# Third norm turned ahead of the last turned values, and the gate-up units moved one place up, in a fused conditioning and attention kernel

### What is the reference?

```
x = rmsnorm(tokens);  x = x * (1 + 0.1 tanh(scale)) + shift
q, k, v = split(x @ qkv_w.T);  rope on q and k
tokens = tokens + attention(q, k, v) @ out_w.T            # self-attention, 16 heads of 16
query = rmsnorm(tokens);  src = rmsnorm(seq_tokens)
update = attention(query @ wq.T, src @ wk.T, src @ wv.T) @ mha_out_w.T   # cross-attention
tokens = tokens + sigmoid([tokens, update] @ gate_w.T) * update
h = rmsnorm(tokens)                                       # the third norm, X3
g, val = split(h @ gu_w.T)                                # gate-up, 8 units of 128 + 128 columns
out = tokens + (silu(g) * val) @ down_w.T
```

### What does the change do?

Only TensorE's program is changed. In the self-attention of a sample with another one behind it, the turn of X3 goes between the matmuls of the last values and the turn of these values; it stood at the start of the border. In the border, gate-up unit 0 goes ahead of the turn of O; unit 1 goes to where unit 0 was, between the turn of O and its projection; unit 2 to where unit 1 was, ahead of the turn of tok1; unit 3 to where unit 2 was, ahead of the projection of the query. Unit 4 stays behind that projection, now alone. The waits go with the units whose banks need them. The other engines' programs and orders stay.

```diff
                             keys_and_values(n, 1, (3,)).then_inc(kv_ps, 1)
+                        if where == "last values" and tail:
+                            turn(5, X3, X3T_ps, ready=(X3_ok, b))
                         if (where, g) == ("second pair", 3):
                             pe.wait_ge(src_in, at(n, 16, 32))
                             turn(SRC_BANK, src, srcT_ps)
...
                     b = n - 1
+                    pe.wait_ge(kv_ok, at(n, 2, 2))
                     if tail:
-                        turn(5, X3, X3T_ps, ready=(X3_ok, b))
+                        pe.wait_ge(fold_ok, 2)
+                        gate_up(b, 0, GU_BANKS[0])
                     pe.wait_ge(O_ok, at(n, NG, 4))
                     turn(4, O, OT_ps)
                     if not tail:
                         keep_clock(0, 1)
-                    pe.wait_ge(kv_ok, at(n, 2, 2))
                     if tail:
-                        pe.wait_ge(fold_ok, 2)
-                        gate_up(b, 0, GU_BANKS[0])
+                        gate_up(b, 1, GU_BANKS[1])
                     pe.wait_ge(OT_ok, at(n, 2, 1))
                     for tt in range(NT):
                         project(OUT_BANKS[tt], 0, tt, OT, w_out, 0, L).then_inc(att_ps, 1)
                     if not tail:
                         keep_clock(0, 1)
+                    pe.wait_ge(srcT_ok, n + 2)
                     if tail:
-                        gate_up(b, 1, GU_BANKS[1])
+                        gate_up(b, 2, GU_BANKS[2])
                     turn(5, tok1, tok1T_ps, ready=(tok1_ok, n))
                     if not tail:
                         keep_clock(0, 1)
-                    pe.wait_ge(srcT_ok, n + 2)
                     if tail:
-                        gate_up(b, 2, GU_BANKS[2])
+                        gate_up(b, 3, GU_BANKS[3])
                     pe.wait_ge(tok1T_ok, n + 1)
                     for tt in range(NT):
                         project(QUERY_BANKS[tt], 0, tt, tok1T, w_min, 0, L).then_inc(cq_ps, 1)
                     if tail:
-                        gate_up(b, 3, GU_BANKS[3])
                         pe.wait_ge(hid_ok, at(b, MT, 1))
```

### Where does the old version spend its time?

One profiled execution on the slowest core, in us unless ns is written; L12 is line 12 of the kernel. 1 busy time (PEld: TensorE's weight loads), 2 busy tenths in 40 slices (PEclk: granted clock), 3 DMA queues, 4 the chain that ended last, 5 costly groups with the idle time before them and its releaser, 6 DMA issues.

```text
span 1630.6 us, 34224 instructions
## 1 busy us (share of the span) xinstructions
PE 1556.0 (95%) x12266; PEld 1103.6 (68%) x12266; DVE 1192.0 (73%) x2881; ACT 849.9 (52%) x1597; POOL 285.7 (18%) x463
## 2 busy tenths in 40 slices
PE   7999998999999999999999999999999999999988
PEld 6677766566666666666666666666666666666666
DVE  6799977777676767676767677767676777767653
ACT  5788863445454545454545454545445454545452
POOL 4677842101010101010101010101010000001010
PEclk9999999999999999999999999999999999999999
DMA  8344432201010101010101010101010101010100
GB/s 274 144 191 182 191 157 97 63 16 45 24 46 23 45 13 54 10 58 10 58 10 51 16 51 16 51 14 54 6 61 6 61 6 61 6 61 6 61 1 13
DMA packets 39714, 94.35 MB, mean 58 GB/s; under 512 B 4928, under 2 KB 20704, under 8 KB 39424
## 3 DMA queue, kind: packets, MB, share of 16 engines
q1 hardware_dynamic: 37152, 86.59, 15.4%
q0 software_dynamic: 2176, 7.22, 1.2%
q10 hardware_dynamic: 352, 0.09, 0.0%
HBM read 56.14 MB, written 37.75 MB: 58 GB/s over the span
## 4 chain that ended last, share of the span: by engine, by line
PE 69%; ACT 10%; DVE 4%; issue 2%; ACTq 0%; POOL 0%; DVEq 0%; POOLq 0%
PE bank L1299 17%; PE bank L1374 14%; PE bank L1279 13%; ACT Pt L1097 8%; PE bank L1385 6%; PE bank L1294 4%; PE bank L1393 4%; PE bank L1363 2%; PE bank L1322 2%; PE bank L1354 2%; PE bank L1288 2%; PE bank L1272 2%; ACT QKT L1085 1%; DVE dead L1677 1%; ACT th L1157 0%
## 5 line engine op out<-in xcount | busy, mean ns | idle before, releaser
L1097 ACT ACTIVATE Pt<-bank 128x1024 f32<-128x1024 f32 x256 | 262.0, 1024 | 229.4 <-PE bank L1299 229.4
L1299 PE MATMUL bank<-QKT 32*128 32x256 f32 x2048 | 289.9, 400 | 20.8 <-ACT Pt L1097 1.6
L1294 PE MATMUL bank<-QKT 32*128 32x256 f32 x2048 | 269.8, 400 | 2.5 <-ACT QKT L1085 2.5
L1299 PEld LDWEIGHTS bank<-QKT 32*128 32x128 f32 x2048 | 175.3, 184 | 141.9 <-ACT Pt L1097 66.8
L1374 PE MATMUL bank<-X3T,w_gu 128*128 128x256 f32 x1024 | 251.2, 384 | 0.7 <-ACT X3T L1150 0.7
L1374 PEld LDWEIGHTS bank<-X3T,w_gu 128*128 128x128 f32 x1024 | 186.4, 191 | 28.1 <-DVE VP L1743 4.6
L1767 DVE TENSOR_REDUCE QS<-bank 128x4 f32<-128x1024 f32 x128 | 155.2, 1223 | 52.5 <-PE bank L1294 50.9
L1767 DVE TENSOR_REDUCE QX<-bank 128x4 f32<-128x1024 f32 x128 | 153.8, 1221 | 47.6 <-PE bank L1294 46.8
L1011 POOL TENSOR_TENSOR rstd<-mse,mhalf 128x1 f32<-128x1 f32 x32 | 18.9, 606 | 906.9 <-DVE mse L1830 906.9
L1294 PEld LDWEIGHTS bank<-QKT 32*128 32x128 f32 x2048 | 165.1, 184 | 16.8 <-issue 10.4
L1090 ACT ACTIVATE QKT<-bank 128x256 f32<-128x256 f32 x128 | 49.1, 384 | 238.6 <-PE bank L1322 238.6
(11 more groups left out here) (272 smaller groups left out, 2750.1 us busy)
## 6 DMA issues: line engine op xcount, KB each, us to landing
o<-stored SPq DMA_DIRECT2D x68, 512.0 KB, 3.3
stored<-o SPq DMA_DIRECT2D x64, 512.0 KB, 2.6
src<-in_fside SPq DMA_DIRECT2D x17, 256.0 KB, 2.7
X<-in_x SPq DMA_DIRECT2D x16, 256.0 KB, 6.3
out_dram<-res SPq DMA_DIRECT2D x15, 256.0 KB, 2.2
qrow<-in_cond SPq DMA_DIRECT2D x17, 128.0 KB, 3.4
w_gu<-in_gu_wT POOLq DMA_DIRECT2D x1, 2048.0 KB, 12.9
w_down<-in_down_wT POOLq DMA_DIRECT2D x1, 1024.0 KB, 14.3
```

Source lines behind the costliest of these rows:

```text
L1097: nc.scalar.activation(Pt[:, g % 2, 2 * pair:2 * pair + 2].rearrange("p j t c -> p (j t c)"), psum[:, 4 * 512:6 * 512], ACT.Exp).then_inc( ...
L1294: return nc.tensor.matmul(ps[j][:, qt * C:(qt + 1) * C], QKT[j * HP:(j + 1) * HP, g, qt * P:(qt + 1) * P], QKT[j * HP:(j + 1) * HP, g, C:2 ...
L1299: return nc.tensor.matmul(ps[4 + j % 2][:, kt * C:(kt + 1) * C], QKT[j * HP:(j + 1) * HP, g, C + kt * P:C + (kt + 1) * P], QKT[j * HP:(j + ...
```

### How fast was the old version?

| what | value |
| --- | --- |
| median of 3 runs | 1633.54 us |
| the profiled execution, its time and its span | 1632.55 us, 1630.6 us |
| TensorE busy | 1556.0 us, 95% of the span |
| VectorE busy | 1192.0 us, 73% |
| ScalarE busy | 849.9 us, 52% |
| GpSimd busy | 285.7 us, 18% |
| TensorE waiting for Oh (the values' copy), by the waits | 7.4 us in 15 waits |
| TensorE waiting for O, by the waits | 5.2 us in 17 waits |

### What did the forecast say?

TensorE was taken to bound the pipeline, each border's loss adding to the end 15 times. The first cross scores start about 1.35 us later, times 15 is 20 us: 1653 us predicted, between 1644 and 1659.

### Did it help?

The kernel now needs 1.5% more time.

The changed kernel took 1657.41 us, the median of 4 runs (1656.33 to 1658.46), beside 1633.05 us before on the same chip: a ratio of 1.015, 95% interval 1.0132 to 1.0167, slower by 24.4 us, or 1.62 us for each of the 15 borders. The profiled execution has a span of 1655.1 us where it was 1630.6.

What follows compares the result with a forecast made beforehand.

Steps and rivals of the forecast that it cites:

- TensorE alone would gain little: In a border, gate-up unit 0 starts at about 877.7 instead of 878.4; TensorE alone gains some 0.2 us a border.
- the later projection hands its delay on through VectorE and ScalarE: In a border, VectorE's fixed program and ScalarE's copies pass the projection of O's delay to the cross scores, about 1.35 us.
- The step where slack was ruled out: `gated` of unit 2 ended at 891.10, ScalarE's unit 4 started at 891.20: no slack for a later X.
- the start of the projection: Projection of O, behind two units (1.73 us each) and the turn of O (0.43): 881.6 instead of 880.18, about 1.4 later.
- The 0.06 us of slack granted behind it: X was to end at about 891.65 instead of 890.24, the first cross scores to start about 1.35 us later.
- The strongest way to the other side: VectorE and ScalarE have slack for the delay, only TensorE's 0.2 us a border counts: 1630 us; no separate chance given.

### Why was the prediction right, and 4 us short?

**The main cause.** The change starts the projection of O 1.58 us later in each of the 15 borders, and VectorE's fixed order puts the next sample's normalising, and so X, behind that projection: X started 1.59 us later, and the first cross scores, which hang on it, 1.58. With the normalising alone moved ahead of the tok1 additions, and TensorE's changed order untouched, the kernel took 1633.88 us in place of 1657.41, as much as the kernel before (1634.21). In that run X came earlier in two ways: it started 0.51 us earlier than in the changed kernel, and its scalings, no longer beside an addition of GpSimd, took 0.60 us in place of 1.61.

**That TensorE alone would gain little (0.2 us a border) was right.** It came to the turn of X 15.68 us after the start of the last values, where it had started that turn at 15.82: 0.14 us of gain. The wait of 0.49 us for Oh was filled, but X3T could only be copied behind Oh and srcT (the turned source tokens of the cross-attention), and 0.63 us of waiting for it came instead. With the turn of X3 moved alone the kernel took 1633.71 us, no difference.

**That the later projection hands its delay on through VectorE and ScalarE was right.** With the units moved up alone, and the turn of X3 and unit 0 left in their places, the kernel took 1661.49 us, all of the loss. The step where slack was ruled out held too: ScalarE's unit 4 now waits for `gated` of unit 2, and X's 1.59 us reach the first cross scores as 1.58. With a third buffer for th and val, which cuts this link, the kernel took 1648.14 us: about 10 of the 24 us came by this way, the rest by the wait for X itself.

**The size was short.** The prediction moved the projection by 1.4 us and the first scores by 1.35, 20 us in all; both measured 1.58, 23.7 us in all by the trace and 24.4 by the runs. The mis-sized term is the start of the projection: unit 0 started 2.63 us after the last values, not 2.54, and its eight matmuls, the first behind a wait, took 1.81 us to the next group where 1.73 were counted; that is the 0.17 us missing there. The 0.06 us of slack granted behind it (X 1.41 us later, the first scores 1.35) was not there either.

**The strongest way to the other side**, slack in that chain and 1630 us, did not come. Even when the chain was given slack, by the earlier normalising, the changed order took 1633.88 us: TensorE came to the turn of X 0.15 us earlier than in the kernel before, and lost it again in the wait for QKT (0.38 us, before 0.16).

### What carries over to other kernels?

Before an idle gap of the busiest engine is filled by moving work ahead of something, ask who waits for what is pushed back: here 0.74 us of idle time in a border were covered, and 1.58 us were lost because a product for VectorE came later. An engine with much idle time can still have none to spare at one place of its fixed order; the row to look for is one whose idle time already ends on the instruction that is to move (1.94 us on the projection of O). Then a step that does not need that product should stand ahead of the wait, not behind it.

### What did the runs show of the hardware?

The same two instructions of VectorE took very different times beside an addition of GpSimd and away from it. X's two scalings took 1.61 us in the changed kernel, where they started 0.07 us behind GpSimd's addition for tok0b (1.27 us), and 0.60 us where they ran after that addition had ended; single ones have a median of 352 ns and a longest of 1352 in the changed kernel. The normalising's two took 1.89 us beside GpSimd's addition for tok2b and 0.88 us moved away from it. When the normalising had moved away, the small scaling for the query stood beside that addition instead, and took 0.72 us in place of 0.16. Not every instruction was slower: the copy of the query, which reads one input from a bank, took its usual 0.48 us beside the addition for tok0b. By these differences the chain from the projection of O to X had about 2 us of such blocking in it, an estimate, in the kernel before as in the changed one.

The Trainium skill, page "SBUF — State Buffer", section "SBUF: two separate sides", says that VectorE and GpSimd share a pair of SBUF ports as an exclusive lock: an instruction of GpSimd, or one of VectorE in a two-port mode or with two SBUF inputs, holds it from start to end when it comes first, and the other waits. The durations agree with it where GpSimd came first. No run shows in which mode X's scalings ran, and none took GpSimd's addition away to show that it alone was the cause.
